# Near value products ahead of the scores in a fused attention and expert block

## The chip, the cores and the metric

One core of one Trainium2 chip runs the whole program. The metric is the device time of one execution in microseconds; lower is better.

## What is computed

For 8 sequences of 2048 rows of 256 numbers: a layer norm with a modulation, an attention with 16 heads of 16 over segments of 128 rows, a gated residual, a second modulated norm, and a layer of 8 experts of which each row takes the best two. Each segment attends to itself and, separately, to every fourth row of its two neighbours on either side; these four are added with a weight of a quarter.

```python
out = _attn(q, k, v)                                  # own segment, 128 keys
for off in (1, 2):
    for sign in (-1, 1):
        n = seg_ids + sign * off                      # a near segment, 32 keys
        cross = _attn(q, kd[:, n], vd[:, n])
        out = out + where(valid, cross * 0.25, 0.0)
x = x + ga * (out @ Wo + bo)
h = layernorm(x) * (1 + cb) + sb
topv, topi = top_k(h @ gate_w, 2)
s = silu(h @ Wu) * (h @ Wv)                           # all 8 experts, rank 64
x = x + gb * sum_k softmax(topv)_k * (s @ Wo)[topi_k]
```

## The kernel before

The unit of work is a pair of segments; there are 64 pairs. The kernel is a software pipeline written out by hand: every engine has a function `step(p, u)` that runs 16 sub-steps t for one value of p, and in each sub-step it issues, in the order in which the lines stand, its part of several pairs at once. While pair p has its exponentials, pair p + 1 has its maxima, pair p + 3 its projections, pair p - 1 its output projection and the first half of its experts, and pair p - 2 its last products. In this document a run through the sixteen sub-steps is a pass. Engines are tied together by semaphores alone; each engine works through its own list in order, so an instruction that waits holds everything behind it.

A sub-step t stands for one half of the pair (i = t // 8) and one pair of heads. On TensorE it has these pieces:

- `scores_for_exp` (L643, L645), into a bank of `ps_s`: four bf16 products, for ScalarE's `exps` (L792).
- `scores_for_max` (L628, L630), into a bank of `ps_m`: four bf16 products for the next pair, for VectorE's `maxima` (L1003).
- `probs_times_v`, two sub-steps behind the exponentials. Its **near products** (L663) take the four neighbours' values; in the trace each counts twice, since f32 products go in two runs. In odd sub-steps its **own products** (L674) follow, four tiles of 32 columns, eight runs in the trace. The last pair of heads has own products of another form (L667), so sub-steps 0 and 1 have eight runs.
- `own_transposed` (L681), in even sub-steps: the own products, copied out by ScalarE's `own_copy` (L798), are turned back into the bank of the near ones. VectorE's `normalise` (L1018, L1021) then divides by the sums. A normalised group covers two sub-steps, so a pair has 8 groups, n = 0 to 7, and they take turns in the two banks `ps_o`.

Around these stand **dense products** in three f32r parts (L456 to L458): the projections of queries, keys and values (`project`, `project_v`), the output projection (`project_out`), the experts' first and second products (`experts_up`, `down`), the gate (`gate_logits`, L588); and transpositions: of x (L496), the maxima (L519), the attention's output (L559), the second norm (`g_transposed`, L580) and the experts (`experts_transposed`, L530).

A near product that opens a bank waits until that bank's previous group is normalised:

```python
if t % 2 == 0:
    wait(pe, norm_done, 8 * p + n - 1)
```

For the first group of pair p that is group 6 of pair p - 1.

VectorE's sub-step 0 has, ahead of the reductions, the gating product of the pair before last (`gated_v`, L1098), which also sets off GpSimd's `expert_weight` (L1232); then `max_parts` (L985 to L994), whose two scalings are L987; then the low part of the experts (`s_low`, L1108). ScalarE's `modulated` (L758, L762) takes the transposed second norm and makes its high part, for which the gate's products wait; VectorE's L1108 makes the low part, for which the experts' first products wait.

Of the kernel before, what the change touches and what calls it, by code (L numbers as in the profile page):

```python
# [53 lines left out]
RING = 4  # L54
# [8 lines left out]
SETUP_A = 22  # L63
ONEHOT_READY = 7
SETUP_P = 12


def view(ap, dims):
# [18 lines left out]
def adaln_block(nc, x, wq, bq, wk, bk, wv, bv, wo, bo, gate_w, w_up, w_gate, w_down, c, wmod, out):  # L87
# [11 lines left out]
    with ctx:  # L99
# [188 lines left out]
        def on(pair):  # L288

            return not isinstance(pair, int) or 0 <= pair < pairs  # L290
# [161 lines left out]
        def _(pe):  # L452
# [57 lines left out]
            def maxima_transposed(p, i):  # L510
                pe.wait_ge(mp_done, 2 * p + i + 1)

                if i == 1:
                    bank_left(p, (qk_evac, 2 * done(p + 3) - (1 if on(p + 3) else 0)),
                              (s2_done, 2 * done(p - 2)))
                else:
                    bank_left(p, (attn_evac, done(p - 2)), (qk_evac, 2 * done(p + 2)))
                for a in range(2):
                    mm = nc.tensor.transpose(maxT[:, a * 64:(a + 1) * 64].bitcast(BF16),  # L519
                                             mparts[:, a, :, :].rearrange("p g h -> p (g h)"), identb[:, :])  # L520
                mm.then_inc(mT_done, 1)

            def experts_transposed(p, i):
                pe.wait_ge(s3_done, 2 * p + i + 1)
                if i == 0:
                    pe.wait_ge(s1_done, 2 * p + 2)
                else:
                    pe.wait_ge(sT_split, 2 * p + 1)
                for e in range(4):
                    mm = nc.tensor.transpose(ps_d[1][:, e * P:(e + 1) * P], s_act[:, i, e * P:(e + 1) * P],  # L530
                                             ident[:, :])
                mm.then_inc(sT_done, 1)
# [151 lines left out]
            def step(p, u):  # L684
                for t in range(16):

                    if t in (0, 2) and on(p - 2):
                        experts_transposed(p - 2, t // 2)  # L690
                    if t == 1 and on(p + 3):
                        x_transposed(p + 3, (u + 3) % RING)
                    if t == 4 and on(p + 3):
                        project_v(p + 3)
                    if t == 4 and on(p):
                        maxima_transposed(p, 1)
                    if t == 5 and on(p - 1):
                        o_transposed(p - 1)
                    if t == 5 and on(p + 3):
                        project(p + 3, 1)  # L700
                    if t == 7 and on(p - 1):
                        project_out(p - 1)
                    if t in (8, 9) and on(p - 2):
                        down(p - 2, t - 8)
                    if t == 10 and on(p - 1):
                        g_transposed(p - 1)
                    if t >= 12 and on(p - 1):
                        experts_up(p - 1, (t - 12) // 2, t % 2)
                    if on(p):
                        scores_for_exp(p, u, t)  # L710
                    if on(p + 1):
                        scores_for_max(p + 1, (u + 1) % RING, t)
                    if t == 9 and on(p + 1):
                        maxima_transposed(p + 1, 0)
                    if t >= 2 and on(p):
                        probs_times_v(p, u, t - 2)
                    if t < 2 and on(p - 1):
                        probs_times_v(p - 1, (u + 3) % RING, t + 14)
                    if t == 0 and on(p - 1):
                        own_transposed(p - 1, 6)  # L720
                    if t >= 4 and t % 2 == 0 and on(p):
                        own_transposed(p, (t - 4) // 2)
                    if t == 3 and on(p + 3):
                        project(p + 3, 0)

                    if t == 11 and on(p - 1):
                        gate_logits(p - 1)
# [5 lines left out]
        def _(act):  # L733
# [98 lines left out]
            def step(p, u):  # L832
                for t in range(16):

                    if t == 0 and on(p - 1):
                        own_copy(p - 1, 6)
                    if t >= 4 and t % 2 == 0 and on(p):
                        own_copy(p, (t - 4) // 2)
                    if t == 4 and on(p):
                        max_evac(p, 1)  # L840
                    if t == 4 and on(p + 3):
# [13 lines left out]

                    if t == 5 and on(p + 3):
                        qk_copy(p + 3, 1)
                    if t == 9 and on(p + 1):
                        max_evac(p + 1, 0)
                    if t == 10 and on(p - 1):  # L860
                        act.wait_ge(gT_done, p)
# [6 lines left out]
                        nc.scalar.activation(ed[:, :], dlt[:, :], ACT.Exp).then_inc(ed_done, 1)  # L868
                    if on(p):
                        exps(p, t)  # L870

                    if t == 3 and on(p + 3):
                        qk_copy(p + 3, 0)

# [17 lines left out]
        def _(dve):  # L892
# [224 lines left out]
            def step(p, u):  # L1117
                for t in range(16):
# [3 lines left out]
                        max_parts(p, 1)  # L1122
                    if t in (0, 2) and on(p - 2):
                        s_low(p - 2, t // 2)
                    if t == 1 and on(p - 1):
                        normalise(p - 1, 6)
                    if t == 3 and on(p + 4) and not (isinstance(p, int) and p == -4):
                        norm1_stats(p + 4, u)
                    if t == 5 and on(p - 1):
# [25 lines left out]
                        expert_weights(p - 1)  # L1155
                    if t == 4 and on(p + 3):
                        v_copy(p + 3, (u + 3) % RING)
                    if t >= 5 and t % 2 and on(p):
                        normalise(p, (t - 5) // 2)
                    if on(p + 1):  # L1160
                        maxima(p + 1, t)
                    if t == 1 and on(p - 1):
# [142 lines left out]
```

## Time and profile before

| | |
|---|---|
| median of 3 runs | 2548.54 us (2548.39 to 2548.79) |
| profiled execution | 2543.03 us |
| its span, first to last instruction | 2541.2 us |
| mean granted clock of TensorE | 0.973 of 2.4 GHz |
| TensorE busy | 2439.7 us, 96% of the span |
| VectorE busy | 2105.0 us, 83% |
| ScalarE busy | 1657.8 us, 65% |
| GpSimd busy | 1224.8 us, 48% |

Busy time counts an instruction from its start to its end; instructions on one engine overlap, so the time that one takes from the next is read from start to start in the time line.

### The profile page before, as it was taken

How to read it: one execution, taken by the hardware profiler on the slowest of the kernel's cores; microseconds unless marked ns; L12 is line 12 of the kernel's file. 1: busy time of each engine (PE TensorE's matmuls, PEld its weight loads, DVE VectorE, ACT ScalarE, POOL GpSimd, SP SyncE). 2: the span in 40 equal slices, each digit the busy share in tenths (PEclk: the TensorE clock that was granted, in tenths of full speed). 3: DMA queues.
4: the chain of work that ended last, by engine and by line, in shares of the span. 5: the costliest groups of instructions: out<-in, count | busy, mean ns of one | idle time of the engine just before them, and what ended most of it. 6: DMA issues, size and time to landing. Idle time of an engine off the chain costs nothing.

```text
span 2541.2 us, 69357 instructions
## 1 busy us (share of the span) xinstructions
PE 2439.7 (96%) x25064; PEld 2177.7 (86%) x25064; DVE 2105.0 (83%) x5469; ACT 1657.8 (65%) x3575; POOL 1224.8 (48%) x1232
## 2 busy tenths in 40 slices
PE   3499999999999999999999999999999999999997
PEld 2388889889888988988988898898898889889886
DVE  3368888888888888888889888888888888888884
ACT  3356666667666667666766666666676666666652
POOL 3235455545545544554554554455455455445432
PEclk7679999999999999999999999999999999999998
DMA  4653564455455445445545545554654554464410
GB/s 109 84 90 66 91 98 74 84 100 79 81 97 87 79 90 98 76 83 101 79 81 96 91 77 88 99 76 81 101 85 77 95 92 78 86 100 77 72 40 24
DMA packets 226818, 213.69 MB, mean 84 GB/s; under 512 B 47392, under 2 KB 218024, under 8 KB 226480
## 3 DMA queue, kind: packets, MB, share of 16 engines
q1 hardware_dynamic: 226480, 209.26, 49.0%
q8 instruction: 203, 3.33, 0.6%
q14 instruction: 135, 1.11, 0.2%
HBM read 80.90 MB, written 22.37 MB: 41 GB/s over the span
## 4 chain that ended last, share of the span: by engine, by line
PE 93%; DVE 1%; DMA 1%; SPq 1%; POOL 1%; issue 1%; ACT 1%; POOLq 0%; DVEq 0%; ACTq 0%
PE ps_o L663 18%; PE ps_d L456 14%; PE ps_d L457 12%; PE ps_d L458 12%; PE ps_o L674 6%; PE ps_s L643 5%; PE ps_m L628 5%; PE ps_s L645 4%; PE ps_m L630 4%; PE ps_d L530 3%; PE ps_d L588 2%; PE ps_o L681 2%; PE ps_o L667 2%; PE ps_d L580 2%; PE ps_d L496 1%; PE ps_d L559 1%
## 5 line engine op out<-in xcount | busy, mean ns | idle before, releaser
L1003 DVE TENSOR_REDUCE mx<-ps_m 128x16 f32<-128x512 f32 x1024 | 698.8, 683 | 74.6 <-PE ps_m L630 68.9
L792 ACT ACTIVATE probs<-ps_s 128x512 f32<-128x512 f32 x1024 | 593.3, 593 | 154.9 <-PE ps_s L645 151.8
L663 PE MATMUL ps_o<-v_blk,probs 128*128 128x68 f32 x4096 | 659.4, 279 | 1.7 <-DVE o_grp L1021 0.9
L663 PEld LDWEIGHTS ps_o<-v_blk,probs 128*128 128x128 f32 x4096 | 553.9, 193 | 2.4 <-issue 1.1
L628 PE MATMUL ps_m<-KS,QS 96*128 96x128 bf16 x2048 | 345.3, 222 | 28.4 <-ACT KD L774 26.7
L643 PE MATMUL ps_s<-QS,KS 106*128 106x128 bf16 x2048 | 349.0, 224 | 7.3 <-DMA QS<-mT 7.3
L1232 POOL TENSOR_TENSOR s_act<-s_act,wexp 128x512 f32<-128x512 f32 x128 | 133.7, 1044 | 437.6 <-DVE wexp L1086 276.9
L630 PE MATMUL ps_m<-KD,QS 96*128 96x128 bf16 x2048 | 340.9, 220 | 0.0
L645 PE MATMUL ps_s<-QS,KD 106*128 106x128 bf16 x2048 | 340.7, 220 | 0.0
L643 PEld LDWEIGHTS ps_s<-QS,KS 106*128 106x128 bf16 x2048 | 190.4, 99 | 99.9 <-issue 81.4
L1021 DVE TENSOR_TENSOR o_grp<-ps_o,rsum 128x320 f32<-128x320 f32 x512 | 251.7, 492 | 17.6
L811 ACT ACTIVATE qk<-ps_d,bqk 128x256 f32<-128x256 f32 x256 | 107.5, 471 | 192.5 <-PE ps_d L458 192.5
L628 PEld LDWEIGHTS ps_m<-KS,QS 96*128 96x128 bf16 x2048 | 199.5, 98 | 33.1 <-issue 22.7
L456 PE MATMUL ps_d<-w_hi,g_hi 128*128 128x512 f32 x512 | 224.1, 438 | 0.1
L1217 POOL TENSOR_TENSOR o_grp<-o_grp 128x512 f32<-128x512 f32 x128 | 164.6, 1286 | 110.2 <-DVE o_grp L1021 110.2
L783 ACT ACTIVATE v_blk<-v_dil 32x256 f32<-32x256 f32 x512 | 214.7, 419 | 4.5
L1205 POOL TENSOR_TENSOR qk<-qk,parts 128x512 f32<-128x512 f32 x128 | 148.6, 1161 | 121.7 <-ACT parts L818 121.7
L645 PEld LDWEIGHTS ps_s<-QS,KD 106*128 106x128 bf16 x2048 | 203.2, 99 | 4.1
L630 PEld LDWEIGHTS ps_m<-KD,QS 96*128 96x128 bf16 x2048 | 202.2, 99 | 0.1
L458 PE MATMUL ps_d<-w_hi,g_lo 128*128 128x512 f32 x512 | 201.0, 393 | 0.0
L457 PE MATMUL ps_d<-w_lo,g_hi 128*128 128x512 f32 x512 | 200.7, 392 | 0.0
L674 PE MATMUL ps_o<-probs,v_ring 128*32 128x128 f32 x3584 | 192.3, 287 | 0.0
(137 smaller groups left out, 6550.2 us busy)
## 6 DMA issues: line engine op xcount, KB each, us to landing
QS<-parts SPq DMA_DIRECT2D x384, 128.0 KB, 4.7
KS<-parts SPq DMA_DIRECT2D x384, 128.0 KB, 6.4
gates<-g_scr SPq DMA_DIRECT2D x64, 384.0 KB, 3.7
v_dil<-v_scr SPq DMA_DIRECT2D x256, 68.0 KB
x_in<-in_L_attn_x_dram SPq DMA_DIRECT2D x64, 256.0 KB, 4.1
x_res<-in_L_attn_x_dram SPq DMA_DIRECT2D x64, 256.0 KB, 2.6
out_dram<-x_res SPq DMA_DIRECT2D x64, 256.0 KB, 4.6
QS<-mT SPq DMA_DIRECT2D x256, 20.0 KB
```

Source lines behind the costliest of these rows:

```text
L456: nc.tensor.matmul(dst, s_hi, m_hi, start=first, stop=False)
L457: nc.tensor.matmul(dst, s_hi, m_lo, start=False, stop=False)
L458: return nc.tensor.matmul(dst, s_lo, m_hi, start=False, stop=last)
L628: nc.tensor.matmul(bank[:, 2 * k * P:(2 * k + 1) * P], q, KS[0:STACK, u, j, k, own], start=True, stop=True)
L630: mm = nc.tensor.matmul(bank[:, (2 * k + 1) * P:(2 * k + 2) * P], q, near_keys(STACK, j, k, 2 * u + i), start=True, stop=True)
L643: nc.tensor.matmul(bank[:, 2 * k * P:(2 * k + 1) * P], KS[0:ROWS, u, j, k, own], q, start=True, stop=True)
L645: mm = nc.tensor.matmul(bank[:, (2 * k + 1) * P:(2 * k + 2) * P], near_keys(ROWS, j, k, 2 * u + i), q, start=True, stop=True)
L663: mm = nc.tensor.matmul(bank[:, at:at + 4 * VW], pr[:, 1, :], v_blk[:, i, k * HP + j, :, :].rearrange("p g w -> p (g w)"), start=True, sto ...
L674: mm = nc.tensor.matmul(bank[h * HC:(h + 1) * HC, 512 - P:512], view(v, [(1, HC)]), probs[:, (t - 1 + half) % PROBS, k, 0, :], start=True, ...
L792: nc.scalar.activation(probs[:, t % PROBS, :, :, :].rearrange("p k n q -> p (k n q)"), ps_s[t % 2][:, :], ACT.Exp).then_inc(exp_done, 1)
L1003: nc.vector.tensor_reduce(mx[:, i, j, :, :].rearrange("p k s -> p (k s)"), ps_m[t % 2][:, :].rearrange("p (s n) -> p s n", n=ND), AX_X, AL ...
L1021: nc.vector.tensor_tensor(o_grp[:, 4 * jj:4 * jj + 4, :, :], view(bank[:, 0:1], [(OW, 4), (VW, NG), (1, DK)]), view(r, [(NG, 4), (1, NG), ...
```

## The change

On TensorE the near products (with the own products and the transposition back) go from behind the scores of their sub-step to a place ahead of them, behind the dense products. The transpositions of the experts (sub-steps 0 and 2), of the second half's maxima (4) and of the second norm (10) go from the front of their sub-step to the place behind the near products and ahead of the scores; that of the first half's maxima (9) goes from behind the scores to the same place. ScalarE's copy of the own products goes from the start of an even sub-step to the odd one before, ahead of its exponentials. VectorE's normalisation goes from odd sub-steps to the even ones before, that of group 6 from sub-step 1 to sub-step 0. The two new constants name sub-steps that are the old ones.

```diff
+OUT_AT = 7
+MAX_AT = 9
...
@@ TensorE, step(p, u) @@
-                    if t in (0, 2) and on(p - 2):
-                        experts_transposed(p - 2, t // 2)
                     if t == 1 and on(p + 3):
                         x_transposed(p + 3, (u + 3) % RING)
                     if t == 4 and on(p + 3):
                         project_v(p + 3)
-                    if t == 4 and on(p):
-                        maxima_transposed(p, 1)
                     if t == 5 and on(p - 1):
                         o_transposed(p - 1)
                     if t == 5 and on(p + 3):
                         project(p + 3, 1)
-                    if t == 7 and on(p - 1):
+                    if t == OUT_AT and on(p - 1):
                         project_out(p - 1)
                     if t in (8, 9) and on(p - 2):
                         down(p - 2, t - 8)
-                    if t == 10 and on(p - 1):
-                        g_transposed(p - 1)
                     if t >= 12 and on(p - 1):
                         experts_up(p - 1, (t - 12) // 2, t % 2)
-                    if on(p):
-                        scores_for_exp(p, u, t)
-                    if on(p + 1):
-                        scores_for_max(p + 1, (u + 1) % RING, t)
-                    if t == 9 and on(p + 1):
-                        maxima_transposed(p + 1, 0)
                     if t >= 2 and on(p):
                         probs_times_v(p, u, t - 2)
                     if t < 2 and on(p - 1):
...
                     if t >= 4 and t % 2 == 0 and on(p):
                         own_transposed(p, (t - 4) // 2)
+                    if t in (0, 2) and on(p - 2):
+                        experts_transposed(p - 2, t // 2)
+                    if t == 4 and on(p):
+                        maxima_transposed(p, 1)
+                    if t == OUT_AT + 3 and on(p - 1):
+                        g_transposed(p - 1)
+                    if t == MAX_AT and on(p + 1):
+                        maxima_transposed(p + 1, 0)
+                    if on(p):
+                        scores_for_exp(p, u, t)
+                    if on(p + 1):
+                        scores_for_max(p + 1, (u + 1) % RING, t)
                     if t == 3 and on(p + 3):
                         project(p + 3, 0)
...
@@ ScalarE, step(p, u) @@
-                    if t == 0 and on(p - 1):
-                        own_copy(p - 1, 6)
-                    if t >= 4 and t % 2 == 0 and on(p):
-                        own_copy(p, (t - 4) // 2)
...
                     if t == 5 and on(p + 3):
                         qk_copy(p + 3, 1)
-                    if t == 9 and on(p + 1):
+                    if t >= 3 and t % 2 and on(p):
+                        own_copy(p, (t - 3) // 2)
+                    if t == MAX_AT and on(p + 1):
                         max_evac(p + 1, 0)
...
@@ VectorE, step(p, u) @@
-                    if t == 1 and on(p - 1):
-                        normalise(p - 1, 6)
...
-                    if t >= 5 and t % 2 and on(p):
-                        normalise(p, (t - 5) // 2)
+                    if t >= 4 and t % 2 == 0 and on(p):
+                        normalise(p, (t - 4) // 2)
+                    if t == 0 and on(p - 1):
+                        normalise(p - 1, 6)
                     if on(p + 1):
                         maxima(p + 1, t)
```

The lists of instructions show the order at three places. Source lines of the changed kernel are two higher on TensorE and one lower on VectorE.

TensorE from the end of sub-step 1 to the scores of sub-step 2, before (L667 is the last run of the pair's last near and own products, L530 the experts' transposition, L643 to L630 the scores, L663 the first near product of the next pair):

```order
L667 MATMUL ps_o<-v_ring,probs 128x17
L530 MATMUL ps_d<-ident,s_act 128x128 x4
L643 MATMUL ps_s<-QS,KS 128x128
...
L630 MATMUL ps_m<-KD,QS 128x128
L663 MATMUL ps_o<-v_blk,probs 128x68 x2
L643 MATMUL ps_s<-QS,KS 128x128
```

and in the change:

```order
L669 MATMUL ps_o<-v_ring,probs 128x17
L645 MATMUL ps_s<-QS,KS 128x128
...
L632 MATMUL ps_m<-KD,QS 128x128
L665 MATMUL ps_o<-v_blk,probs 128x68 x2
L532 MATMUL ps_d<-ident,s_act 128x128 x4
L645 MATMUL ps_s<-QS,KS 128x128
```

The near product now stands ahead of the experts' transposition and its scores.

VectorE from the low part of the experts in sub-step 0, before (`mx` are the reductions of sub-steps 0 and 1, `rsum` and `o_grp` the normalisation, of group 6 and then of group 7):

```order
L1108 TENSOR_TENSOR sT_lo<-ps_d,sT_hi 128x512
L1003 TENSOR_REDUCE mx<-ps_m 128x16
L1018 RECIPROCAL rsum<-ps_o 128x20
L1021 TENSOR_TENSOR o_grp<-ps_o,rsum 128x320
L1003 TENSOR_REDUCE mx<-ps_m 128x16
```

and in the change:

```order
L1107 TENSOR_TENSOR sT_lo<-ps_d,sT_hi 128x512
L1017 RECIPROCAL rsum<-ps_o 128x20
L1020 TENSOR_TENSOR o_grp<-ps_o,rsum 128x320
L1002 TENSOR_REDUCE mx<-ps_m 128x16 x2
L1017 RECIPROCAL rsum<-ps_o 128x20
```

Group 6 is now normalised ahead of the first reduction.

TensorE at the own products of sub-step 3, before (L674 the own products, L456 to L458 the dense products of the projection of queries):

```order
L630 MATMUL ps_m<-KD,QS 128x128
L663 MATMUL ps_o<-v_blk,probs 128x68 x2
L674 MATMUL ps_o<-probs,v_ring 32x128 x4
L456 MATMUL ps_d<-h_hi,w_hi 128x256
L457 MATMUL ps_d<-h_lo,w_hi 128x256
L458 MATMUL ps_d<-h_hi,w_lo 128x256
```

and in the change:

```order
L665 MATMUL ps_o<-v_blk,probs 128x68 x2
L676 MATMUL ps_o<-probs,v_ring 32x128 x4
L645 MATMUL ps_s<-QS,KS 128x128
...
L632 MATMUL ps_m<-KD,QS 128x128
L458 MATMUL ps_d<-h_hi,w_hi 128x256
L459 MATMUL ps_d<-h_lo,w_hi 128x256
```

The own products now meet scores, and the dense products follow the maximum scores.

## Rows read from the trace of the kernel before

**Rows 1.** The page: the chain that ended last, shares of the span by engine.

```profile
PE 93%; DVE 1%; DMA 1%; SPq 1%; POOL 1%; issue 1%; ACT 1%; POOLq 0%; DVEq 0%; ACTq 0%
```

**Rows 2.** TensorE's waits: who for whom, us in total, times, longest us.

```profile
PE ps_o L663 <- DVE o_grp L1021: 0.9, 1, 0.9
```

**Rows 3.** GpSimd's time line: start and length in us, [idle before <- releaser].

```profile
1205.18 1.04 POOL L1232 TENSOR_TENSOR s_act<-s_act,wexp 128x512 f32<-128x512 f32 x1 [2.55 <-DVE s_act L1098]
...
1242.47 1.04 POOL L1232 TENSOR_TENSOR s_act<-s_act,wexp 128x512 f32<-128x512 f32 x1 [2.55 <-DVE s_act L1098]
```

**Rows 4.** TensorE's time line where own products meet dense ones.

```profile
1221.73 0.43 PE L674 MATMUL ps_o<-probs,v_ring 128*32 128x128 f32 x8
1222.09 0.39 PE L456 MATMUL ps_d<-w_hi,sT_hi 128*128 128x256 f32 x1
1222.31 0.28 PE L457 MATMUL ps_d<-w_lo,sT_hi 128*128 128x256 f32 x1
1222.43 0.28 PE L458 MATMUL ps_d<-w_hi,sT_lo 128*128 128x256 f32 x1
```

**Rows 5.** TensorE's time line in the start-up, dense products behind maximum scores.

```profile
98.63 0.44 PE L456 MATMUL ps_d<-h_hi,w_hi 128*128 128x256 f32 x1
98.91 0.28 PE L457 MATMUL ps_d<-h_lo,w_hi 128*128 128x256 f32 x1
```

**Rows 6.** The same stretch: busy us of each engine, PEclk the granted clock.

```profile
98.63:98.91 0.28, 0.28 (x4) 0.28 (x2) 0.28 (x1) 0.00 (x0) 0.09 (x2) 0.70 0.00 0
```

**Rows 7.** TensorE's time line: near products behind scores, then behind transpositions.

```profile
1205.46 0.39 PE L663 MATMUL ps_o<-v_blk,probs 128*128 128x68 f32 x2
1205.68 0.34 PE L667 MATMUL ps_o<-v_ring,probs 128*128 128x17 f32 x2
...
2500.96 0.34 PE L663 MATMUL ps_o<-v_blk,probs 128*128 128x68 f32 x2
2501.14 0.34 PE L667 MATMUL ps_o<-v_ring,probs 128*128 128x17 f32 x2
```

**Rows 8.** TensorE's time line behind the last maximum scores of a pass.

```profile
1203.61 0.61 PE L663 MATMUL ps_o<-v_blk,probs 128*128 128x68 f32 x4
...
1204.52 0.66 PE L530 MATMUL ps_d<-ident,s_act 128*128 128x128 f32 x4
...
1209.14 0.61 PE L663 MATMUL ps_o<-v_blk,probs 128*128 128x68 f32 x4
```

**Rows 9.** VectorE's time line behind the same scores.

```profile
1203.82 0.69 DVE L1003 TENSOR_REDUCE mx<-ps_m 128x16 f32<-128x512 f32 x1 [0.40 <-PE ps_m L630]
...
1205.15 1.12 DVE L987 TENSOR_SCALAR negm<-mx 128x32 f32<-128x32 f32 x2
...
1206.70 0.68 DVE L1108 TENSOR_TENSOR sT_lo<-ps_d,sT_hi 128x512 fp32r<-128x512 f32 x1
1207.31 0.68 DVE L1003 TENSOR_REDUCE mx<-ps_m 128x16 f32<-128x512 f32 x1
1207.90 0.27 DVE L1018 RECIPROCAL rsum<-ps_o 128x20 f32<-128x20 f32 x1
1208.21 0.49 DVE L1021 TENSOR_TENSOR o_grp<-ps_o,rsum 128x320 f32<-128x320 f32 x1
```

**Rows 10.** VectorE's time line: the same scalings in sub-step 8.

```profile
1225.03 0.28 DVE L987 TENSOR_SCALAR negm<-mx 128x32 f32<-128x32 f32 x2
```

**Rows 11.** TensorE's time line from the second norm's transposition to the experts.

```profile
1227.52 0.66 PE L580 MATMUL ps_d<-ident,xn 128*128 128x128 f32 x4
...
1230.37 1.06 PE L588 MATMUL ps_d<-gatew,g 128*128 128x8 f32 x8
1231.29 0.48 PE L456 MATMUL ps_d<-w_hi,g_hi 128*128 128x512 f32 x1
```

**Rows 12.** ScalarE's time line: the second norm's high part.

```profile
1229.26 0.63 ACT L762 ACTIVATE g_hi<-g 128x512 fp32r<-128x512 f32 x1
```

**Rows 13.** VectorE's time line: the second norm's low part.

```profile
1229.93 0.95 DVE L1108 TENSOR_TENSOR g_lo<-g,g_hi 128x512 fp32r<-128x512 f32 x1 [0.35 <-ACT g_hi L762]
```

## The prediction

> **What bounds the kernel now.** I read the page's chain first, then TensorE's waits, then the time lines of one pass. The chain that ended last is 93% TensorE, with 1% each for VectorE and the DMA queues [rows 1]; over the whole span the near products waited once for VectorE's normalised groups, 0.9 us [rows 2]. So TensorE works without a gap, and a pass over one pair costs what its instructions take there: GpSimd's weighting of the experts, once a pass, starts at 1205.18 and again at 1242.47, 37.29 us apart [rows 3], and 64 such passes are 2387 us of a span of 2541. Two things can therefore change the time: what TensorE loses where one kind of product meets another, and a wait of TensorE that today's order keeps covered. VectorE is the engine to watch, since it has 83% of the span itself.
>
> **What is moved, and the joins on TensorE.** No instruction is added or removed; the same products meet other neighbours. A pass has sixteen sub-steps.
>
> *Own products, then dense products (gone at three places: into sub-steps 4, 8 and 14).* Behind the eight own products the first dense one holds TensorE from 1222.09 to 1222.31, 0.22 us, the next 0.12 [rows 4]: 0.10 lost. The own products are now followed by scores (or by the transposed maxima). 3 x 0.10 = -0.30 us a pass.
>
> *Maximum scores, then dense products (new at seven places: 3, 7, 8, 9, 13, 14, 15).* The trace has this join once, in the start-up. The first dense product takes 98.63 to 98.91, 0.28 us, at a granted clock of 0.70 on the mean [rows 5, 6]: 0.28 x 0.70 = 0.20 at the full 2.4 GHz, 0.08 more than 0.12. The other bound is what a near product loses behind scores: two take 0.22 there (1205.46 to 1205.68) and 0.18 behind transpositions (2500.96 to 2501.14) [rows 7], so 0.04. I take 0.06, between the two: 7 x 0.06 = +0.42. The Trainium skill ("TensorE: Matmul & The Clock Gate", section on LDWEIGHTS) prices a weight load by its columns, at 1.2 of them in a ns, for 128 an estimate of 107 ns; behind a score of about 57 ns 0.05 of it would stick out, so by the page this term is 0.35 and the sum below 0.63 a pass instead of 0.70. The trace's 0.04 to 0.08 has room for both.
>
> *Near products no longer behind scores (ten places: 1, 4, 5, 7 to 9, 12 to 15).* Each saves the same 0.22 - 0.18 = 0.04 [rows 7]: -0.40. That this holds behind dense products too is not in the trace; if it doesn't, the saving is nothing.
>
> Sum of the joins: -0.30 + 0.42 - 0.40 = about -0.3 us a pass. Bounds: -0.7 if the dense products lose nothing behind scores, +0.25 if they lose 0.08 and the near products save nothing.
>
> **The wait that loses its cover.** The first near product of a pair, in sub-step 2, writes a bank that VectorE must have read: it waits for the normalisation of the seventh group of the pair before. Before, the last maximum scores of a pass end at 1203.61 and this near product starts at 1209.14 [rows 8], 5.53 us. Between them lie: four near and eight own products (to 1204.52), a transposition of experts with its scores (to 1205.46) [rows 7, 8], then eight near products, the transposition back, the transposition of x, scores, eight near products, and once more a transposition of experts with its scores. In the new order the four near and eight own products (0.91) stand ahead of those last scores, and one transposition of experts with its scores (0.94) stands behind the near product. TensorE arrives after 5.53 - 0.91 - 0.94 = 3.68 us.
>
> VectorE's chain starts from the same scores. It is idle for 0.40 before the last maximum (1203.82), so scores start it, and it can't come earlier. Then follow the gating product, the maxima's parts and the low part of the experts, at 1206.70; the next instruction starts at 1207.31 [rows 9]. The normalisation stands there now, one reduction earlier than before. It takes 1207.90 to 1208.21 + 0.49 = 1208.70, 0.80. So the bank is free 1207.31 - 1203.61 + 0.80 = 4.50 us after the scores. TensorE, there at 3.68, waits 0.82, with the hand-over about 0.85 (0.8 to 1.0). Before, the bank was free at 1208.70 and the product came at 1209.14, with 0.44 to spare. Behind the waiting product stand the second transposition of experts, all scores, and through these ScalarE and VectorE: nothing passes it, so the whole pass is late.
>
> What makes this chain long is one pair of scalings in the maxima's parts: 1.12 us at 1205.15, against 0.28 for the same pair in the other half (1225.03) [rows 9, 10]. GpSimd's weighting runs at the same time, 1205.18 to 1206.22 [rows 3], and the pair ends just behind it, at 1206.27. The change moves neither: both follow the same gating product. The Trainium skill ("SBUF — State Buffer", section "Who interferes with whom") says that such a scaling and a GpSimd instruction take turns at a shared port pair, whoever comes second waiting for the whole of the first. The trace agrees in this place (1.12 beside GpSimd's product, 0.28 without), and by the rule the delay stays.
>
> **A second, smaller wait.** The transposition of the second norm starts at 1227.52 and the gate's products at 1230.37, 2.85 us later [rows 11]. Now four near products and the transposition back stand ahead of it, five by 0.11 [rows 7], so 2.30 are left. ScalarE's high part ends at 1229.26 + 0.63 = 1229.89, 2.37 after the transposition's start [rows 12]: a wait of 0.07. The gate's products take 0.92 (1230.37 to 1231.29) [rows 11], but VectorE's low part is ready only 1229.93 + 0.95 - 1229.89 = 0.99 after ScalarE [rows 12, 13]: 0.07 more at the first dense product behind them. Together +0.15 (nothing, if the two engines start earlier, to 0.3, if VectorE is behind).
>
> ScalarE's copy of the own products moves ahead of the exponentials of its sub-step, and TensorE's transposition back keeps its distance from it; nothing for it. The near products now come one set of scores earlier behind their exponentials; they have the dense products ahead of them in most sub-steps. SP's queue is in the same order; nothing.
>
> **Sum.** -0.3 + 0.85 + 0.15 = +0.70 us a pass, by 64 passes +45 us. The profiled execution took 2543.0 (span 2541.2), so 2588 by its own measure; the median of the runs is 2548.5, 5.5 above it, and on that scale the forecast is 2593.
>
> **Rivals.**
> 1. *Faster: VectorE's chain is shorter than today's rows.* The place is the pair of scalings. At 0.28 in place of 1.12 the chain is 3.66, just below TensorE's 3.68, and that wait is gone; the pass is -0.3 + 0.15 = -0.15, in all -10 us, 2539. It decides from where the chain is some 0.70 shorter (3.8), since there the sum is nought. For it: the fast pair exists. Against it: GpSimd's product is started by the same instruction as before. 14%; around the balance point 5%.
> 2. *The joins don't pay.* Dense products lose 0.08 behind scores and near products save nothing behind dense ones: +0.25 for -0.3, so +1.25 a pass, +80 us, 2628. For it: the one row of the join at 98.63. Against: it is from a stretch of changing clock. 10%.
> 3. *The exponentials bind instead.* If ScalarE, held by its four copies of v or the transposed maxima, were late for the near products of the sub-steps without dense ones (2, 3, 6, 10, 11), 0.1 each would add 0.5 a pass, 32 us: 2625. TensorE's waits before show next to none of it. 3%.
>
> That the change does nothing is excluded for the order of TensorE and VectorE; for the output chain its named sub-steps equal the old ones.
>
> **How the numbers follow.** The forecast has 68%; its own bounds (joins -0.6 to 0, first wait 0.8 to 1.0, second 0 to 0.3) give +0.2 to +1.3 a pass, 2561 to 2632. The 80% range adds a little below, for the way to the balance point, and takes in rival 2: 2550 to 2630; outside remain rival 1 and the tails. 0.2%, 5 us, is about what a measurement of this kernel can tell from no change. Faster by more: rival 1, 0.14. Within: 0.05. Slower: 0.68 + 0.10 + 0.03 = 0.81.
>
> **What would show it.** Right: near products in TensorE's waits behind VectorE's groups, 64 times about 0.85 us; the gate's products behind ScalarE's high part, and dense ones behind VectorE's low part, under 0.1 each; a first dense product behind maximum scores of about 0.18; a pass of 38.0. Wrong: no such wait (rival 1), or a pass without its waits longer than 37.3 (rival 2).

## The result and the profile after

The changed kernel takes 2700.32 us (median of 4 runs, 2696.25 to 2704.76); the kernel before, on the same chip, 2548.47 (2546.62 to 2548.79). The ratio is 1.060, 95% interval 1.057 to 1.062: slower by 152 us, where 45 were forecast and the range ended at 2630.

| | before | after |
|---|---|---|
| profiled execution, its span | 2543.03, 2541.2 us | 2704.76, 2702.9 us |
| mean granted clock of TensorE | 0.973 | 0.946 |
| TensorE busy | 2439.7 us, 96% | 2502.6 us, 93% |
| VectorE busy | 2105.0 us, 83% | 2134.8 us, 79% |

The chain that ended last, of the page of after:

```profile
PE 73%; DVE 13%; ACT 7%; issue 3%; DMA 1%; SPq 1%; POOL 1%; DVEq 0%; POOLq 0%; ACTq 0%
```

TensorE had 93% of it [rows 1]; now a fifth belongs to VectorE and ScalarE. The first two of TensorE's waits in after (who for whom, us in total, times, longest us):

```profile
PE ps_o L665 <- DVE o_grp L1020: 55.7, 62, 1.7
PE ps_d L458 <- DVE g_lo L1107: 41.9, 61, 0.7
```

Both waits that the prediction named are there: the near products behind VectorE's normalisation, 0.90 us each (0.85 forecast), and the experts' first dense product behind the low part of the second norm, 0.69 each (0.07 forecast).

**The first wait.** VectorE's time line in after, from the last maximum scores of a pass (columns as in [rows 9]):

```profile
1197.89 0.69 DVE L1002 TENSOR_REDUCE mx<-ps_m 128x16 f32<-128x512 f32 x1 [0.36 <-PE ps_m L632]
...
1199.22 1.13 DVE L986 TENSOR_SCALAR negm<-mx 128x32 f32<-128x32 f32 x2
...
1200.78 0.68 DVE L1107 TENSOR_TENSOR sT_lo<-ps_d,sT_hi 128x512 fp32r<-128x512 f32 x1
1201.38 0.27 DVE L1017 RECIPROCAL rsum<-ps_o 128x20 f32<-128x20 f32 x1
1201.69 0.49 DVE L1020 TENSOR_TENSOR o_grp<-ps_o,rsum 128x320 f32<-128x320 f32 x1
```

and TensorE's in the same stretch:

```profile
1197.63 0.22 PE L632 MATMUL ps_m<-KD,QS 96*128 96x128 bf16 x1
1197.69 0.39 PE L665 MATMUL ps_o<-v_blk,probs 128*128 128x68 f32 x2
...
1201.23 0.22 PE L632 MATMUL ps_m<-KD,QS 96*128 96x128 bf16 x1
1202.32 0.63 PE L665 MATMUL ps_o<-v_blk,probs 128*128 128x68 f32 x4 [0.88 <-DVE o_grp L1020]
```

From the end of the scores (1197.69) to the free bank (1201.69 + 0.49 = 1202.18) are 4.49 us; 4.50 were forecast. TensorE's last scores issue at 1201.23, and a near product follows scores after 0.06 (1197.63 to 1197.69), so it is there at 1201.29, after 3.60 (3.68). It starts at 1202.32, 0.14 behind the free bank and 1.03 late.

**The second wait.** TensorE's time line in after, from the gate's products:

```profile
1224.31 1.06 PE L590 MATMUL ps_d<-gatew,g 128*128 128x8 f32 x8
1226.04 0.68 PE L458 MATMUL ps_d<-w_hi,g_hi 128*128 128x512 f32 x1 [0.67 <-DVE g_lo L1107]
1226.51 0.63 PE L459 MATMUL ps_d<-w_lo,g_hi 128*128 128x512 f32 x1
1226.94 0.63 PE L460 MATMUL ps_d<-w_hi,g_lo 128*128 128x512 f32 x1
```

VectorE's and GpSimd's there:

```profile
1224.29 1.70 DVE L1107 TENSOR_TENSOR g_lo<-g,g_hi 128x512 fp32r<-128x512 f32 x1
```

```profile
1222.94 1.27 POOL L1238 TENSOR_TENSOR x_res<-x_res,y 128x512 f32<-128x512 f32 x1 [3.92 <-DVE y L1102]
1224.16 1.27 POOL L1216 TENSOR_TENSOR o_grp<-o_grp 128x512 f32<-128x512 f32 x1
```

The low part takes 1.70 us in place of 0.95 [rows 13], and GpSimd's first sum over the groups (L1216) runs beside it: the sum ends at 1224.16 + 1.27 = 1225.43, the low part 0.56 behind that, at 1225.99. The kernel before has such a neighbour too. There the 0.95 stands beside GpSimd's last sum, which ends at 1229.05 + 1.27 = 1230.32, and the low part at 1230.88 is again 0.56 behind. Over that whole run the low part takes 0.69 to 1.23 us (min, median, max in ns, first and last start):

```profile
1229.05 1.27 POOL L1239 TENSOR_TENSOR x_res<-x_res,y 128x512 f32<-128x512 f32 x1 [3.30 <-DVE y L1103]
```

```profile
L1108 DVE TENSOR_TENSOR g_lo<-g,g_hi x64: 692/932/1233, 184.0 to 2519.2; 128x512 fp32r<-128x512 f32 x64
```

**What was not in the prediction.** The dense products behind that wait start 0.43 apart (1226.51 to 1226.94). The same stretch, and a later pass with the same wait, by 2 us (length, then busy us of TensorE, its weight loads, VectorE, ScalarE and GpSimd; the last three columns are the granted clock, the DMA share and GB/s):

```profile
1224.00:1226.00 2.00, 1.36 (x15) 1.13 (x11) 1.88 (x3) 1.99 (x6) 1.92 (x3) 1.00 1.17 118
1226.00:1228.00 2.00, 1.96 (x5) 1.58 (x6) 1.67 (x10) 0.96 (x3) 1.30 (x2) 0.55 1.17 140
1228.00:1230.00 2.00, 2.00 (x14) 1.74 (x14) 0.19 (x1) 0.60 (x1) 0.00 (x0) 0.60 0.81 238
1230.00:1232.00 2.00, 2.00 (x15) 1.66 (x11) 1.78 (x4) 0.60 (x1) 0.00 (x0) 1.00 0.39 95
...
1306.00:1308.00 2.00, 1.36 (x6) 1.12 (x7) 1.82 (x7) 1.53 (x4) 1.83 (x3) 1.00 1.16 126
```

Behind the wait TensorE falls from 2.4 to 1.2 GHz, and it is back at 2.4 in the fourth row. It does so in 39 of the 59 passes counted and not in the others (the last row); each of the 39 falls begins 1.5 to 2.9 us after the first of the gate's products. VectorE's copies of the logits, one a pass, show what it costs:

```profile
1386.44 0.16 DVE L1057 COPY logits<-ps_d 128x16 f32<-128x16 f32 x1
...
1426.72 0.16 DVE L1057 COPY logits<-ps_d 128x16 f32<-128x16 f32 x1
...
1465.45 0.16 DVE L1057 COPY logits<-ps_d 128x16 f32<-128x16 f32 x1
```

A pass with a fall takes 40.28 us, one without 38.73; the mean over 50 passes is 39.81, where the kernel before had 37.32.

**The joins** on TensorE in after, dense products behind maximum scores and near products behind dense ones:

```profile
1194.87 0.22 PE L632 MATMUL ps_m<-KD,QS 96*128 96x128 bf16 x1
1194.90 0.48 PE L458 MATMUL ps_d<-w_hi,g_hi 128*128 128x512 f32 x1
1195.22 0.40 PE L459 MATMUL ps_d<-w_lo,g_hi 128*128 128x512 f32 x1
1195.45 0.40 PE L460 MATMUL ps_d<-w_hi,g_lo 128*128 128x512 f32 x1
...
1219.93 0.56 PE L665 MATMUL ps_o<-v_blk,probs 128*128 128x68 f32 x4
1220.42 0.43 PE L676 MATMUL ps_o<-probs,v_ring 128*32 128x128 f32 x8
...
1222.82 0.61 PE L665 MATMUL ps_o<-v_blk,probs 128*128 128x68 f32 x4
1223.36 0.43 PE L676 MATMUL ps_o<-probs,v_ring 128*32 128x128 f32 x8
```

The first dense product is 0.32 long instead of 0.23, but starts 0.03 behind the last score instead of 0.06: 0.06 lost, as put in the sum. Four near products take 0.49 behind dense ones (1219.93) and 0.54 behind scores (1222.82), so they do gain there, 0.05 a place where 0.04 was put.

### The profile page after: what moved, and what is told of

Same layout as the page of the kernel before. It is cut to its first block, busy times and chain, and to the rows that moved or that the text cites. A ratio compares the mean times of both kernels' runs of the same rounds, so it can differ in the third digit from the quotient of the medians.

```text
span 2702.9 us, 69357 instructions
## 1 busy us (share of the span) xinstructions
PE 2502.6 (93%) x25064; PEld 2258.7 (84%) x25064; DVE 2134.8 (79%) x5469; ACT 1667.3 (62%) x3575; POOL 1254.9 (46%) x1232
## 4 chain that ended last, share of the span: by engine, by line
PE 73%; DVE 13%; ACT 7%; issue 3%; DMA 1%; SPq 1%; POOL 1%; DVEq 0%; POOLq 0%; ACTq 0%
PE ps_o L665 13%; PE ps_d L458 12%; PE ps_d L460 11%; PE ps_d L459 11%; PE ps_o L676 5%; PE ps_s L645 4%; DVE g_lo L1107 4%; PE ps_m L630 3%; PE ps_s L647 3%; PE ps_m L632 3%; DVE negm L986 2%; ACT g L760 2%; PE ps_o L683 2%; DVE s_act L1097 2%; ACT g_hi L764 1%
## 5 line engine op out<-in xcount | busy, mean ns | idle before, releaser
L665 PE MATMUL ps_o<-v_blk,probs 128*128 128x68 f32 x4096 | 643.5, 276 | 55.8 <-DVE o_grp L1020 55.7
L665 PEld LDWEIGHTS ps_o<-v_blk,probs 128*128 128x128 f32 x4096 | 596.9, 199 | 90.8 <-issue 62.1
L794 ACT ACTIVATE probs<-ps_s 128x512 f32<-128x512 f32 x1024 | 606.2, 592 | 103.4 <-PE ps_s L647 87.4
L630 PE MATMUL ps_m<-KS,QS 96*128 96x128 bf16 x2048 | 351.0, 225 | 31.1 <-ACT KD L776 27.1
L800 ACT ACTIVATE own_sb<-ps_o 128x128 f32<-128x128 f32 x448 | 123.9, 276 | 312.2 <-PE ps_o L676 310.6
L458 PE MATMUL ps_d<-w_hi,g_hi 128*128 128x512 f32 x512 | 239.7, 468 | 41.9 <-DVE g_lo L1107 41.9
L645 PEld LDWEIGHTS ps_s<-QS,KS 106*128 106x128 bf16 x2048 | 199.8, 102 | 86.0 <-issue 65.8
L630 PEld LDWEIGHTS ps_m<-KS,QS 96*128 96x128 bf16 x2048 | 203.1, 99 | 36.4 <-issue 25.0
L460 PE MATMUL ps_d<-w_hi,g_lo 128*128 128x512 f32 x512 | 218.9, 428 | 0.0
L459 PE MATMUL ps_d<-w_lo,g_hi 128*128 128x512 f32 x512 | 215.9, 422 | 0.0
L1017 DVE RECIPROCAL rsum<-ps_o 128x20 f32<-128x20 f32 x512 | 141.0, 275 | 81.2 <-PE ps_o L683 80.0
L1238 POOL TENSOR_TENSOR x_res<-x_res,y 128x512 f32<-128x512 f32 x64 | 81.6, 1275 | 256.6 <-DVE y L1102 256.6
```

What stands on the lines that cost most here:

```text
L458: nc.tensor.matmul(dst, s_hi, m_hi, start=first, stop=False)
L459: nc.tensor.matmul(dst, s_hi, m_lo, start=False, stop=False)
L460: return nc.tensor.matmul(dst, s_lo, m_hi, start=False, stop=last)
L630: nc.tensor.matmul(bank[:, 2 * k * P:(2 * k + 1) * P], q, KS[0:STACK, u, j, k, own], start=True, stop=True)
L645: nc.tensor.matmul(bank[:, 2 * k * P:(2 * k + 1) * P], KS[0:ROWS, u, j, k, own], q, start=True, stop=True)
L665: mm = nc.tensor.matmul(bank[:, at:at + 4 * VW], pr[:, 1, :], v_blk[:, i, k * HP + j, :, :].rearrange("p g w -> p (g w)"), start=True, sto ...
```

## The experiments

All start from the changed kernel, but for E4. The times are medians; the ratio is to the kernel before on the same chip. A **fall** is a stretch in which the granted clock, read in steps of 1 us, is under 1.00; they are counted from 200 us after the start to 160 us before the end of the span. A **pass** is the mean over 50 of them between two copies of the logits, falls included. The last column says which waits TensorE has in a pass, and whether work was added to it.

| run | us | ratio, interval | pass | falls | pauses |
|---|---|---|---|---|---|
| before | 2548 | 1 | 37.32 | 0 | none |
| after | 2700.3 | 1.060 (1.057 to 1.062) | 39.81 | 39 | first and second |
| E1 | 2586.7 | 1.016 (1.014 to 1.018) | 37.95 | 0 | first |
| E8 | 2590.9 | 1.016 (1.014 to 1.018) | 37.94 | 0 | first |
| E2 | 2588.0 | 1.016 (1.015 to 1.018) | 37.86 | 0 | another |
| E3 | 2588.1 | 1.015 (1.014 to 1.017) | 37.85 | 0 | another |
| E4 | 2581.0 | 1.014 (1.012 to 1.015) | 37.88 | 0 | ahead of the gate's products |
| E5 | 2515.7 | 0.989 (0.987 to 0.990) | 36.88 | 0 | none |
| E6 | 2584.5 | 1.015 (1.013 to 1.017) | 37.91 | 7 | second |
| E11 | 2633.7 | 1.033 (1.032 to 1.035) | 38.77 | 21 | second; half of E9's added work |
| E9 | 2684.5 | 1.053 (1.051 to 1.055) | 39.58 | 35 | second; added work of the first one's length |
| E7 | 2660.1 | 1.045 (1.043 to 1.046) | 39.01 | 20 | first; one put in at the second's place |
| E10 | 2727.8 | 1.069 (1.065 to 1.074) | 40.34 | 41 | first and second; added work |
| E12 | 2639.7 | 1.036 (1.035 to 1.038) | 38.80 | 0 | first; added work |

**E1: group 3 normalised behind the low part, group 4 at its old place.**

```diff
-                    if t >= 4 and t % 2 == 0 and on(p):
+                    if (t == 11 or t == 13 or t >= 4 and t % 2 == 0 and t != 10 and t != 12) and on(p):
                         normalise(p, (t - 4) // 2)
```

> VectorE normalises groups 3 and 4 at their old places (3 behind the low part of the second norm, so that GpSimd's sum of these groups starts behind it too); all else as in the change. Theory A (GpSimd's sums beside it make the low part 1.70 us, TensorE then waits 0.69 a pass, and its clock falls behind that wait): the low part takes 0.7 to 0.95 us, the dense products wait under 0.15, no pass shows TensorE at half clock, the first wait stays at 0.9; 2700 - 42 - 77 = 2581 us (2570 to 2595). Rival B (the clock falls because of the gate's products behind scores or because of the first wait): half clock stays in some 39 passes, 2700 - 42 = 2658. Rival C (the low part is slow for another reason): it stays at 1.7 us and the time at 2700.

2586.7 us. The first row is the low part over the whole run, the second GpSimd's sum, which in that pass starts behind a low part of 1216.79 to 1217.48:

```profile
L1107 DVE TENSOR_TENSOR g_lo<-g,g_hi x64: 691/693/693, 188.3 to 2563.1; 128x512 fp32r<-128x512 f32 x64
```

```profile
1218.28 1.29 POOL L1216 TENSOR_TENSOR o_grp<-o_grp 128x512 f32<-128x512 f32 x1 [1.56 <-DVE o_grp L1020]
```

Second wait and falls are gone together, 114 us with them; the first wait stays (55.8 us, 62 times). Theory A.

**E8: only GpSimd is held back; group 3 stays ahead of the low part (group 4 as in E1).**

```diff
+                    if t == 10 and on(p - 1):
+                        pool.wait_ge(g_split, p)
                     if t == 10 and on(p - 2):
                         last_sum(p - 2, u)
```

> Group 3 is normalised where the change has it, ahead of the low part, but GpSimd's sums wait until the low part is written (group 4 at its old place, since it needs those sums). Theory A (it is GpSimd's sums beside it that make the low part 1.70 us): low part 0.69 us, no second wait, no half clock, 2587 us (2580 to 2597). Rival C (the low part is slow by VectorE's own order): 1.7 us, 2690 to 2700.

2590.9 us, no second wait, no falls, and the low part by itself:

```profile
L1107 DVE TENSOR_TENSOR g_lo<-g,g_hi x64: 691/693/694, 185.4 to 2565.6; 128x512 fp32r<-128x512 f32 x64
```

VectorE's order up to the low part is the change's there, so it is GpSimd's sums beside it that made 1.70 of 0.69. The rows of after say which of the two stands beside it: L1238 ends at 1222.94 + 1.27 = 1224.21, ahead of the low part's start at 1224.29, so it is L1216.

**E2 and E3: the first wait's remedy alone, and with E1's.** VectorE normalises group 6 ahead of the maxima's parts, which go to sub-step 1; the first norm's statistics go from sub-step 3 to 4.

```diff
-                    if t == 0 and on(p):
-                        max_parts(p, 1)
+                    if t == 0 and on(p - 1):
+                        normalise(p - 1, 6)
...
+                    if t == 1 and on(p):
+                        max_parts(p, 1)
...
-                    if t == 3 and on(p + 4) and not (isinstance(p, int) and p == -4):
+                    if t == 4 and on(p + 4) and not (isinstance(p, int) and p == -4):
                         norm1_stats(p + 4, u)
```

> VectorE normalises group 6 right behind the gating product, and makes the maxima's parts in sub-step 1 and the first norm's statistics behind the copy of v in sub-step 4; all else as in the change. Theory A (the first wait is VectorE's order in sub-step 0 alone, and it has nothing to do with the clock): the near products of sub-step 2 wait for nothing, the second wait of 0.69 and the passes at half clock stay; 2700 - 57 = 2643 us (2630 to 2660). Rival D (the clock falls because of the two pauses together): half clock goes too, 2700 - 57 - 77 = 2566. Rival E (VectorE is full, a wait moves elsewhere): 2690 to 2710.

> Both of the others at once: TensorE in the changed order, without either wait. Theory A: what is left of the change is its joins, -0.3 a pass, and no clock loss: 2548 - 20 = 2528 us (2520 to 2540), faster than both kernels. Rival F (the joins cost more than the time lines of one pass show): 2548 or above. Rival E (VectorE is full, a wait moves elsewhere): 2560 or more.

2588.0 and 2588.1 us: no waits for groups, no falls, but none of the gain. E2's time is in none of its three ranges: it lost the second wait too, which A had left in it. In E3 VectorE, its statistics gone from there, stands idle for the values (row below), and TensorE waits later, for the second norm (24.6 us in 58 times):

```profile
1202.03 0.69 DVE L1027 TENSOR_TENSOR v_ring<-ps_d,bv_bc 128x512 f32<-128x512 f32 x1 [1.92 <-PE ps_d L460]
```

That is rival E, by my own third move. In E2 the low part takes 0.69 as well (0.693 in the median), so E2 tells nothing of the clock. It starts just ahead of GpSimd's sum there, and now the sum is the one that takes longer, 1.79 in place of E1's 1.29:

```profile
1218.23 0.69 DVE L1107 TENSOR_TENSOR g_lo<-g,g_hi 128x512 fp32r<-128x512 f32 x1
```

```profile
1218.28 1.79 POOL L1216 TENSOR_TENSOR o_grp<-o_grp 128x512 f32<-128x512 f32 x1
```

**E5: E3 with the statistics back in sub-step 3.**

```diff
-                    if t == 4 and on(p + 4) and not (isinstance(p, int) and p == -4):
+                    if t == 3 and on(p + 4) and not (isinstance(p, int) and p == -4):
                         norm1_stats(p + 4, u)
```

> As the kernel with both remedies, but the first norm's statistics are back at their place in sub-step 3, where they fill VectorE's 1.92 us of idle time ahead of the copy of v. Theory A (the joins are worth -0.3 a pass, and the loss of the kernel with both remedies came from VectorE's idle time there): no wait for the second norm's transposition; 2548 - 20 = 2528 us (2520 to 2540), faster than both kernels. Rival E (VectorE can't follow this order without a wait): a wait of 0.3 or more a pass somewhere, 2550 or above.

2515.7 us, 0.989 (0.987 to 0.990): faster than both kernels, the best version here, and a little below A's 2520 to 2540, with its chain at 90% TensorE. A pass is 36.88, 0.44 below the kernel before. The maxima's parts, now away from GpSimd's weighting, are short (0.27):

```profile
1192.79 0.69 DVE L1107 TENSOR_TENSOR sT_lo<-ps_d,sT_hi 128x512 fp32r<-128x512 f32 x1
...
1194.12 0.27 DVE L986 TENSOR_SCALAR negm<-mx 128x32 f32<-128x32 f32 x2
...
1196.14 0.68 DVE L1107 TENSOR_TENSOR sT_lo<-ps_d,sT_hi 128x512 fp32r<-128x512 f32 x1
```

```profile
1192.08 1.04 POOL L1231 TENSOR_TENSOR s_act<-s_act,wexp 128x512 f32<-128x512 f32 x1 [2.45 <-DVE s_act L1097]
...
1196.31 1.29 POOL L1216 TENSOR_TENSOR o_grp<-o_grp 128x512 f32<-128x512 f32 x1
```

The rows also show another low part, that of the experts, beside GpSimd's work. Begun inside GpSimd's weighting (1192.79, in 1192.08 to 1193.12) it takes 0.69; begun just ahead of the sum (1196.14) it takes 0.68, and the sum keeps its 1.29. Neither engine is held. This low part reads one operand from PSUM, `ps_d`; the slow one has both in SBUF. The Trainium skill ("SBUF — State Buffer", section "Who interferes with whom") draws the line there: a VectorE instruction with two SBUF inputs contends with a GpSimd instruction that reads SBUF, one with a single SBUF input, outside the two-port modes, does not. The traces agree on both sides: with two SBUF inputs whichever engine came second took longer (VectorE 1.70 against 0.69 in after, GpSimd 1.79 against 1.29 in E2), with one input neither did.

**E6: E5 without E1's part, so the second wait alone.**

```diff
-                    if (t == 11 or t == 13 or t >= 4 and t % 2 == 0 and t != 10 and t != 12) and on(p):
+                    if t >= 4 and t % 2 == 0 and on(p):
                         normalise(p, (t - 4) // 2)
```

> Only the first wait's remedy, with the statistics at their place: VectorE normalises group 6 ahead and makes the maxima's parts in sub-step 1; groups 3 and 4 stay at the change's places. Theory A (GpSimd's sums run beside the low part, the wait that follows lowers the clock, whatever the first wait does): low part 1.7 us, second wait 0.5 to 0.7, half clock in a good part of the passes; 2528 + 42 + 70 = 2640 us (2600 to 2650). Rival D (the clock needs both pauses): second wait but no half clock, 2570. Rival H (without the first wait VectorE is late enough for the low part to miss GpSimd's sums): low part 0.7, no second wait, 2530 to 2545.

2584.5 us, between D's 2570 and A's 2600. The second wait is that of the change (41.9 us in 61, low part 1.71 in the median), but only 7 passes fall. That looked like rival D, both pauses together; so the clock was taken up by itself.

**E9, E11: TensorE work in the first wait's place.** E6, with near products done twice (the same values again): in sub-steps 2 and 3 (E9, the diff), in sub-step 2 (E11, where the list is `(0,)`).

```diff
+                    for again in range(2 if t in (0, 1) else 1):
                         mm = nc.tensor.matmul(bank[:, at:at + 4 * VW], pr[:, 1, :],
```

> The kernel that has the second wait but not the first, with TensorE work of about the first wait's length in its place: the near products of sub-steps 2 and 3 are done twice (same values again, some 0.85 us a pass). The pass is then about as long as the change's, without its first pause. Theory J (the clock falls in many passes only where both pauses are there): half clock stays in at most 10 passes; 2584 + 55 = 2639 us. Theory K (the pause behind the gate's products is enough, and which passes fall depends on the length of the pass): half clock in 20 passes or more; 2584 + 55 + 20 to 70 = 2660 to 2710.

> As the kernel with work in the first wait's place, but with half of that work (near products of sub-step 2 alone, some 0.4 us a pass). Theory J: half clock in at most 10 passes; 2584 + 27 = 2611 us. Theory K: a number of passes that is neither that of the kernel without this work (7) nor that of the one with twice as much; 2611 to 2680.

35 falls and 21, with the wait of E6 in each (41.8 us in 61): theory K. No first pause is needed; the same pause lowers the clock in 7, 21 or 35 passes as the pass grows longer (a pass without a fall takes 37.67 us in E6, 38.11 in E11, 38.54 in E9).

**E10: the change, with the near products of sub-step 6 done twice.**

```diff
+                    for again in range(2 if t in (4,) else 1):
                         mm = nc.tensor.matmul(bank[:, at:at + 4 * VW], pr[:, 1, :],
```

> The change as it is, with the near products of sub-step 6 done twice (some 0.4 us of TensorE work a pass, far from both pauses). Theory J (both pauses together lower the clock): half clock in about as many passes as in the change, 39; 2700 + 27 = 2727 us. Theory K (the length of the pass decides which passes fall): another number of passes and another pattern; anything from 2645 to 2760.

2727.8 us and 41 falls: J's numbers, and no evidence against K, which had named no number. Its runs spread (2711 to 2737).

**E7: E1 with a wait put back by hand.**

```diff
                 pe.wait_ge(g_split, p + 1)
+                if i == 0 and n == 0:
+                    pe.wait_ge(norm_done, min(8 * p + 12, 8 * pairs))
```

> The kernel without the second wait, with a wait of about the same length put back at the same place by hand: the first dense product of the experts also waits for the normalisation of group 3, which VectorE does right behind the low part. GpSimd's sums stay behind the low part. Theory A (TensorE's clock falls behind a pause that follows the gate's products, whatever makes the pause): wait of 0.5 to 0.7 a pass, half clock in a good part of the passes; 2587 + 38 + 50 to 75 = 2675 to 2700 us. Rival I (the clock falls for another reason than the pause): wait as said, no half clock, 2587 + 38 = 2625.

2660.1 us, below A's 2675 to 2700 and well above I's 2625: the wait came out at 0.43 a pass, shorter than meant (27.3 us in 63 times), and 20 passes fall, with a low part of 0.693. So a pause behind the gate's products is enough, whatever makes it. The pass grew by 39.01 - 37.95 = 1.06, 68 us; 20 falls of 1.55 are 31 of them, where A gave 50 to 75, and the wait is 37.

**E12: E1, with the near products of sub-steps 6 and 7 done twice.**

```diff
+                    for again in range(2 if t in (4, 5) else 1):
                         mm = nc.tensor.matmul(bank[:, at:at + 4 * VW], pr[:, 1, :],
```

> The kernel with the first wait and without the second, its pass made as long as that of the kernel with work in the first wait's place (38.9 us): the near products of sub-steps 6 and 7 are done twice. Theory L (a pause lowers the clock only where it follows the gate's small products; the first wait, 0.9 us between full products, does not, however long the pass): no pass at half clock; 2587 + 55 = 2642 us (2632 to 2652). Rival M (any pause of that length does it in a pass of that length): half clock in 20 passes or more, 2670 to 2710.

2639.7 us, no fall, with the first wait in place (57.3 us in 64 times). At 38.80 a pass, 0.9 us of pause between full products leaves the clock alone; in E9 and in the change, whose passes without a fall take 38.54 and 38.73, 0.69 behind the gate's products does not. Theory L.

**E4: the kernel before, with only the second norm's transposition behind the scores of sub-step 10.**

```diff
-                    if t == 10 and on(p - 1):
-                        g_transposed(p - 1)
...
                     if t >= 4 and t % 2 == 0 and on(p):
                         own_transposed(p, (t - 4) // 2)
+                    if t == 10 and on(p - 1):
+                        g_transposed(p - 1)
```

> The kernel before with one move of the change: the transposition of the second norm behind the near products and the scores of its sub-step; VectorE keeps its order. Theory A (the second wait is long only because VectorE's low part is slowed): the low part stays near 0.95 us, waits of at most 0.3 a pass at the gate and the first dense product, no half clock: 2548 + 5 to 20 = 2553 to 2568 us. Rival G (the later transposition is itself enough for the wait and the clock): half clock in a good part of the passes, 2600 to 2650.

2581.0 us, above A's 2553 to 2568 and below G's 2600. Neither the low part (0.692 in the median) nor the clock did it; the move also passes the scores, which I had left out, and the gate's products then wait for ScalarE:

```profile
1208.93 1.06 PE L588 MATMUL ps_d<-gatew,g 128*128 128x8 f32 x8 [0.52 <-ACT g_hi L762]
```

By the rows: the transposition's 2.85 to the gate less the near products and the transposition back, five by 0.11, and eight scores by 0.06, leaves 1.82; the high part needs 2.37 [rows 11, 12]: 0.55. In the change the scores stay behind it, and this wait is small.

## Why the prediction was wrong, step by step

The direction and the two waits were right, the time was not: what hangs on one row, taken too short, adds more than twice the forecast loss.

- **TensorE bounds the kernel, so its joins and waits are the sum.** Right. E5, the change's order on TensorE without pauses, is TensorE's alone again.
- **Joins, -0.3 a pass.** Right in sign, a little small: E5's pass, with both waits gone, is 0.44 shorter, inside the bounds. The term of the dense products behind scores came out as put (0.06 each), that of the near products a little larger (0.05 for 0.04).
- **First wait, +0.85.** Right in mechanism and place; mis-sized a little. E1 less E5 is 37.95 - 36.88 = 1.07, just above the range of 0.8 to 1.0. The chain and TensorE's arrival were forecast to 0.1; the hand-over to TensorE is 0.14 behind the free bank, and TensorE was a little earlier.
- **The scalings stay at 1.12.** Right (1.13), and E5 shows the rival's 0.27 once they are moved away from the weighting.
- **Second wait, +0.15.** This step failed. ScalarE's part held: the gate's products start 2.38 behind the transposition (1221.93 to 1224.31), 2.37 forecast. VectorE's part did not: I took the 0.95 of the low part from its row [rows 13] as a property of the instruction. It is 0.69 alone and 1.70 beside GpSimd's first sum, and the change moves that sum onto it: group 3 is normalised ahead of the low part now, and so its sum starts before. The 0.95 was itself a slowed one, 0.56 behind the end of another GpSimd sum. I asked of the scalings what runs beside them, and not of the low part. Of the moved normalisation I counted VectorE's time and TensorE's wait, but not the GpSimd work that it sets off. A pass without a fall is 38.73 against 37.87 in E1, so the term is 0.86 where 0.15 was put.
- **The clock.** No step had it. It is worth 39.81 - 37.32 = 2.49, less -0.44 + 1.07 + 0.86 = 1.49: 1.00 a pass, 64 us; the other way, 39 falls of 1.55 (40.28 - 38.73) are 60 us. It came with the second wait: E1 and E8 have neither, and a pause put in at the same place brought it back (E7). Had that wait been seen at its length, the forecast would still have been some 60 us short.

The three terms by 64 passes (95 us) and the 39 falls (60 us) make 155 us; the two profiled spans differ by 162, so nothing large is left out.

What stays open is which passes fall. In after the falls are some 41 and 78 us apart, mostly in turn, in E6 some 304 or 341, at the same wait in every pass. The number grows with the pass in the runs with that wait (7, 21, 35, 39 and 41 falls in E6, E11, E9, after and E10, where a pass without a fall takes 37.67, 38.11, 38.54, 38.73 and 39.18 us), but a rule that gives the number for another kernel was not found.

## What to carry to other kernels

Before an instruction is moved, list what its end sets off on the other engines, and look at what stands beside that then: here a normalisation moved by one sub-step took a GpSimd sum onto a VectorE instruction with two SBUF inputs that TensorE waits for. A duration in a row is that of its neighbourhood; look for the shortest and the longest of the same form before it goes into a sum. A pause right behind the gate's small products cost more than its length here (no run tried such a pause behind other small products), and moving the cause (E5: two orders on VectorE) turned a loss of 6% into a gain of 1%.

## What the runs showed of the hardware

- TensorE's clock fell behind pauses of 0.43 and 0.69 us that follow the gate's eight products (0.92 us [rows 11]), and not behind one of 0.9 us between full products (E12) or of 0.52 ahead of the gate's (E4, in a shorter pass of 37.88 us). A fall to 1.2 GHz cost 1.55 us.
- With the same pause in every pass, some passes fell and others did not, in a pattern (39 of 59 in after, some 41 and 78 us apart). The Trainium skill ("TensorE: Matmul & The Clock Gate", section "Part 1: The HAM clock gate (the "warmup" mystery)") says that the gate's own time runs freely and does not start with the kernel; the pattern agrees with that.
- A VectorE subtraction of 128 x 512 with both operands in SBUF took 0.69 us alone and 1.70 when a GpSimd sum had begun 0.13 before it; begun 0.05 ahead of the sum it kept 0.69, and the sum took 1.79 in place of 1.29. With one operand in PSUM it took 0.69 inside GpSimd's weighting, and 0.68 beside the same sum, which kept 1.29.
